# A graph network's output stage: eight slots for row and delta-row tiles, all turns written out, sums of row statistics in PSUM

**Trace summary.** How to read it: one execution, slowest core, us unless ns; L and a number is a source line. 1 busy time by engine, 2 the same in 40 slices (tenths; PEclk the granted TensorE clock), 3 DMA queues, 4 the chain that set the end, 5 groups by cost and what they waited for, 6 DMA issues and landing times. The chain is left out here.

```text
span 1781.1 us, 27251 instructions
## 1 busy us (share of the span) xinstructions
PE 1393.6 (78%) x7121; PEld 1009.1 (57%) x7121; DVE 1346.1 (76%) x5582; ACT 851.5 (48%) x2253; POOL 1107.8 (62%) x1198
## 2 busy tenths in 40 slices
PE   1778877877885773853999999999999858788772
PEld 0555555655663663742666666666666536666561
DVE  6477768577677977942787878888788939898983
ACT  2476666444454652630333333333333316777774
POOL 3767766777777777775446666666666534544440
PEclk9887787899987555555999999999999968888886
DMA  3667678767754983632344444444434326788872
GB/s 102 207 206 235 206 223 251 251 209 220 233 185 151 292 287 105 209 134 70 83 120 119 125 132 131 121 123 133 132 110 141 124 110 226 266 270 264 267 252 87
DMA packets 215600, 316.64 MB, mean 178 GB/s; under 512 B 27002, under 2 KB 131782, under 8 KB 215472
## 3 DMA queue, kind: packets, MB, share of 16 engines
q1 hardware_dynamic: 169496, 207.29, 37.6%
q0 software_dynamic: 31488, 56.69, 12.1%
q10 hardware_dynamic: 14488, 51.22, 7.2%
HBM read 168.82 MB, written 154.13 MB: 181 GB/s over the span
## 5 line engine op out<-in xcount | busy, mean ns | idle before, releaser
L674 POOL DMA_INDIRECT gathered_f<-in_x,gather_idx x392 | 374.1, 954 | 164.3 <-issue 111.8
L1404 PE MATMUL ps_p_g<-bases_sb_g,gathered_t_g 128*128 128x512 f32 x784 | 374.8, 599 | 1.4 <-DVE odd_g L1633 0.9
L1633 DVE SCALAR_TENSOR_TENSOR even_g<-ps_p_g,coef,even_g 128x128 f32<-128x128 f32 x588 | 201.5, 343 | 107.6 <-ACT odd_g L1485 107.0
L1317 POOL DMA_INDIRECT delta_table<-rows,scatter_idx x197 | 198.4, 1007 | 120.5 <-DVE rows L1628 67.0
L1332 POOL DMA_INDIRECT gathered_g<-x_table,gather_idx x196 | 188.9, 964 | 119.7 <-PE ps_t_g L1387 61.7
L2010 POOL TENSOR_TENSOR rows<-rows,a_all_o 128x256 f32<-128x256 f32 x196 | 140.7, 751 | 178.1 <-DMA rows<-delta_table 154.7
L683 POOL DMA_INDIRECT x_table<-rows,scatter_idx x197 | 201.3, 1022 | 65.7 <-issue 62.2
L1484 ACT ACTIVATE even_g<-ps_p_g,coef 128x128 f32<-128x128 f32 x196 | 72.1, 368 | 323.5 <-PE ps_p_g L1404 302.6
L1633 DVE SCALAR_TENSOR_TENSOR odd_g<-ps_p_g,coef,odd_g 128x128 f32<-128x128 f32 x588 | 199.6, 340 | 0.0
L1404 PEld LDWEIGHTS ps_p_g<-bases_sb_g,gathered_t_g 128*128 128x128 f32 x784 | 133.5, 192 | 99.9 <-issue 87.1
L1408 PEld LDWEIGHTS ps_g_g<-xg_g 128*128 128x128 f32 (+1 forms) x784 | 118.8, 192 | 94.8 <-issue 93.8
(11 more groups left out here) (353 smaller groups left out, 2985.7 us busy)
## 6 DMA issues: line engine op xcount, KB each, us to landing
sums_table<-rows SPq DMA_DIRECT2D x98, 256.0 KB, 4.9
xin_f<-in_x SPq DMA_DIRECT2D x48, 512.0 KB, 4.1
x_table<-xin_f ACTq DMA_DIRECT2D x48, 512.0 KB
delta_table<-rows SPq DMA_DIRECT2D x48, 512.0 KB
xg_g<-x_table SPq DMA_DIRECT2D x48, 512.0 KB
rows<-x_table SPq DMA_DIRECT2D x48, 512.0 KB, 4.8
rows<-delta_table SPq DMA_DIRECT2D x48, 512.0 KB, 6.5
out<-rows ACTq DMA_DIRECT2D x48, 512.0 KB, 6.4
```

The lines of the kernel that those rows point to most:

```text
L674: nc.gpsimd.indirect_dma_start(out=ends[:, s, e, j, :], out_offset=None, in_=m["x"][:, :], in_offset=bass.IndirectOffsetOnAxis(ap=gather_i ...
L1317: nc.gpsimd.indirect_dma_start(out=m["delta_table"][:, :], out_offset=bass.IndirectOffsetOnAxis(ap=scatter_idx[:, col:col + 1], axis=0), i ...
L1404: mm(ps_p[:, j % 2, half, :, :], ends_t[:, i % 2, j * P:(j + 1) * P], bases_sb[:, half * 512:(half + 1) * 512], start=True, stop=True).the ...
L1633: return stt(out, ps_p[:, j % 2, b // 4, b % 4, :], coef[:, t, b:b + 1], out, ALU.mult, ALU.add)
```

**Starting point.**

- time, median of 3 runs: 1784.62 us (1781.64 to 1787.77)
- the profiled execution: 1782.81 us, span 1781.1 us
- VectorE (DVE) busy over the span: 1346.1 us (76%)
- TensorE (PE) busy over the span: 1393.6 us (78%)
- first VectorE operation of the output stage's turns: at 1469.78 us
- last VectorE operation: at 1764.49 us
- DMA, 1500 to 1740 us: 62.85 MB, mean 262 GB/s

**Reference program.**

```python
    ft = accum * norm
    ft = ft + w_bias + x @ w_loop
    mu = jnp.mean(ft, axis=0)
    var = jnp.mean((ft - mu) ** 2, axis=0)
    ft = bn_gamma * (ft - mu) / jnp.sqrt(var + EPS) + bn_beta
    return jax.nn.relu(ft)
...
x = _layernorm(x + _L1_gnn_ref(x, ...), axis=-1)

def _layernorm(x, axis=-1, eps=1e-05):
    m = jnp.mean(x, axis=axis, keepdims=True)
    v = jnp.var(x, axis=axis, keepdims=True)
    return (x - m) / jnp.sqrt(v + eps)
```

**Patch.** The x1 and delta tiles get eight slots each instead of four; the load of turn t waits for turn t - 8, and the semaphores that go with these tiles are eight too. All engines run the 49 turns as straight code, no loop. The row statistics are put together in another way: one tensor_reduce over the two halves of what bn_stats wrote gives the sums of means and of squared deviations, into a PSUM tile; the difference of means is made twice, once into SBUF and once into PSUM; its square is one operation on the two; the variance goes to an SBUF tile of its own. Apart from `tensor_reduce` and the reciprocal, which read one operand, each of these operations and the shift reads one operand from SBUF and one from PSUM. The reciprocal comes behind both parts of bn_stats, and the shift waits for it on a semaphore of its own.

```diff
@@ -44,6 +44,7 @@
 STEP_EVERY = 2
 EARLY_STEPS = (NG - FIRST_STEP) // STEP_EVERY + 1
 DRAIN = 4
+DEEP = 8
 FILL = 8
 SMALL_STEPS = NG + 2
 FETCH_AT = NG - 5
@@ -1787,6 +1788,31 @@
                 .then_inc(s_var, 1)
 
 
+def output_stats_steps(nc, st, part, diff, var, x, n):
+
+    tt, stt = nc.vector.tensor_tensor, nc.vector.scalar_tensor_tensor
+    halves = st.rearrange("p n (h k) -> p n k h", h=2)
+
+    def rows(a, b):
+        for j in range(a, b):
+            last = nc.vector.bn_stats(st[:, j, :], x[:, j, :])
+        return last
+
+    def sums():
+        return nc.vector.tensor_reduce(part[:, 0:2, :].rearrange("p k n -> p n k"), halves[:, :, 1:3, :], AX.X, ALU.add)
+
+    def differences():
+        stt(diff, st[:, :, 4], -2.0, part[:, 0, :], ALU.mult, ALU.add)
+        return stt(part[:, 2, :], st[:, :, 4], -2.0, part[:, 0, :], ALU.mult, ALU.add)
+
+    def square():
+        return stt(diff, diff, D / 4.0, part[:, 2, :], ALU.mult, ALU.mult)
+
+    def finish():
+        return tt(var, diff, part[:, 1, :], ALU.add)
+    return rows, sums, differences, square, finish
+
+
 def output(nc, m):
 
     rows, ident = m["rows"], m["ident"]
@@ -1806,7 +1832,7 @@
 
             return rows[:, 4 * CH * n:(4 * n + slots) * CH, :].rearrange("p (s j) d -> p s j d", s=slots)
 
-        x1, delta, z, y = space(0, 4), space(1, 4), space(2, 4), space(3, 4)
+        x1, delta, z, y = space(0, DEEP), space(2, DEEP), space(4, 4), space(5, 4)
         split_f = sb("split_f", [3, 2 * D])
         split_b = sb("split_b", [3, 3, 2 * D], BF16)
         a_row = sb("a_row", [3, D])
@@ -1817,46 +1843,50 @@
         w_scaled = sb("w_scaled", [D, D])
         x1_t = sb("x1_t", [P, 2, CH * P])
         st = sb("st", [P, 4, CH, 6])
-        mv = sb("mv", [P, 4, 3, CH])
+        diff = sb("diff", [P, 4, CH])
+        var = sb("var", [P, 4, CH])
         sd = sb("sd", [P, 4, CH])
         rstd = sb("rstd", [P, 4, CH])
         shift = sb("shift", [P, 4, CH])
         ps_t = ps("ps_t", [P, 2, G * P])
         ps_u = ps("ps_u", [P, 2, CH, D])
         ps_a = ps("ps_a", [P, 512])
+        ps_m = ps("ps_m", [P, 512])
+        mv = ps_m[:, 0:4 * CH * 3].rearrange("p (s k j) -> p s k j", s=4, k=3)
         turned, turned_sb, lin = (sems(n) for n in ("turned", "turned_sb", "lin"))
-        x_in, x_used, d_in, d_scaled, zed, sd_ready, scale_ready, normed, x_out = (
-            sems(n, 4) for n in ("x_in", "x_used", "d_in", "d_scaled", "zed", "sd_ready", "scale_ready",
-                                 "normed", "x_out"))
-        s_add, s_relu, s_stat, s_rows, s_sqrt, s_sqrt_done, s_a, s_bc, s_ready, s_tail = (
-            sems(n, 1)[0] for n in ("add", "relu", "stat", "rows", "sqrt", "sqrt_done", "a", "bc", "ready", "tail"))
+        x_in, x_used, d_in, d_scaled = (sems(n, DEEP) for n in ("x_in", "x_used", "d_in", "d_scaled"))
+        zed, sd_ready, scale_ready, normed, x_out = (
+            sems(n, 4) for n in ("zed", "sd_ready", "scale_ready", "normed", "x_out"))
+        s_add, s_relu, s_stat, s_rstd, s_rows, s_sqrt, s_sqrt_done, s_a, s_bc, s_ready, s_tail = (
+            sems(n, 1)[0] for n in ("add", "relu", "stat", "rstd", "rows", "sqrt", "sqrt_done", "a", "bc", "ready", "tail"))
         block = c.enter_context(nc.Block())
         STATS = 4
 
         @block.sync
         def _(sp):
             def load(t):
-                s4, u4 = t.slot(4), t.uses(4)
-                sp.wait_ge(x_used[s4], u4)
-                sp.dma_start(x1[0:t.np, s4, :, :], m["x1_table"][ds(t.g * CHUNK, t.np * CH), :]
-                             .rearrange("(p j) d -> p j d", j=CH)).then_inc(x_in[s4], 16)
-                if not t.starts:
-                    sp.wait_ge(s_add, 2 * (t.g - 3))
-                sp.dma_start(delta[0:t.np, s4, :, :], m["delta_table"][ds(t.g * CHUNK, t.np * CH), :]
-                             .rearrange("(p j) d -> p j d", j=CH)).then_inc(d_in[s4], 16)
-            in_turns(sp, load)
+                s8, u8 = t.g % DEEP, t.g // DEEP
+                if u8 > 0:
+                    sp.wait_ge(x_used[s8], u8)
+                sp.dma_start(x1[0:t.np, s8, :, :], m["x1_table"][ds(t.g * CHUNK, t.np * CH), :]
+                             .rearrange("(p j) d -> p j d", j=CH)).then_inc(x_in[s8], 16)
+                if u8 > 0:
+                    sp.wait_ge(s_add, 2 * (t.g - DEEP + 1))
+                sp.dma_start(delta[0:t.np, s8, :, :], m["delta_table"][ds(t.g * CHUNK, t.np * CH), :]
+                             .rearrange("(p j) d -> p j d", j=CH)).then_inc(d_in[s8], 16)
+            each_turn(load)
 
         @block.tensor
         def _(pe):
             mm = nc.tensor.matmul
 
             def turn_rows(t):
-                s, u, s4, u4 = t.slot(), t.uses(), t.slot(4), t.uses(4)
-                pe.wait_ge(x_in[s4], 16 * (u4 + 1))
+                s, s8 = t.slot(), t.g % DEEP
+                pe.wait_ge(x_in[s8], 16 * (t.g // DEEP + 1))
                 for h in range(2):
                     pe.wait_ge(turned_sb[h], t.g)
                     for j in range(G):
-                        last = nc.tensor.transpose(ps_t[:, h, j * P:(j + 1) * P], x1[:, s4, h * G + j, :], ident[:, :])
+                        last = nc.tensor.transpose(ps_t[:, h, j * P:(j + 1) * P], x1[:, s8, h * G + j, :], ident[:, :])
                     last.then_inc(turned[h], 1)
 
             def body(t):
@@ -1879,7 +1909,7 @@
             mm(ps_a[:, 0:D], m["ones_row"][:, :], a_row[0:1, :], start=True, stop=True).then_inc(s_bc, 1)
             turn_rows(Turn(0, 0))
             pe.wait_ge(s_ready, 1)
-            in_turns(pe, body)
+            each_turn(body)
 
         @block.scalar
         def _(act):
@@ -1894,7 +1924,7 @@
             def deviation(t):
                 s4, u4 = t.slot(4), t.uses(4)
                 act.wait_ge(zed[s4], u4 + 1)
-                nc.scalar.activation(sd[:, s4, :], mv[:, s4, 1, :], ACT.Sqrt, bias=m["eps_col"][:, :],
+                nc.scalar.activation(sd[:, s4, :], var[:, s4, :], ACT.Sqrt, bias=m["eps_col"][:, :],
                                      scale=1.0 / D).then_inc(sd_ready[s4], 1)
 
             def normalise(t, j0, j1):
@@ -1924,7 +1954,7 @@
             act.wait_ge(s_sqrt, 1)
             nc.scalar.activation(r[:, 1, :], r[:, 0, :], ACT.Sqrt).then_inc(s_sqrt_done, 1)
             turned_out(Turn(0, 0))
-            in_turns(act, lambda t: step(t, t.prev(), t.prev() and t.prev().prev()), peeled=2)
+            each_turn(lambda t: step(t, t.prev(), t.prev() and t.prev().prev()))
             step(None, LAST, LAST.prev())
             normalise(LAST, 0, CH)
             for s in range(4):
@@ -1947,6 +1977,11 @@
             link(nc.vector.tensor_copy(a_all[:, :], ps_a[:, 0:D]))
             tt(w_scaled[:, :], m["wloop_sb"][:, :], a_all[:, :], ALU.mult).then_inc(s_ready, 1)
 
+            def steps_of(t):
+                s4 = t.slot(4)
+                return output_stats_steps(nc, st[:, s4, :, :], mv[:, s4, :, :], diff[:, s4, :], var[:, s4, :],
+                                          z[:, s4, :, :], CH)
+
             def step(t, p):
 
                 halves = [slice(h * G, (h + 1) * G) for h in range(2)]
@@ -1955,63 +1990,66 @@
                     stat = LoopChain(dve, s_stat, STATS, p.g)
                     stat.n = 1
                     stat.wait(1)
-                    parts, finish = row_stats_steps(nc, st[:, q4, :, :], mv[:, q4, :, :], P, z[:, q4, :, :], CH)
+                    _, sums, differences, square, finish = steps_of(p)
                 if t:
                     s, u, s4, u4 = t.slot(), t.uses(), t.slot(4), t.uses(4)
+                    s8, u8 = t.g % DEEP, t.g // DEEP
                     add = LoopChain(dve, s_add, 2, t.g)
                     dve.wait_ge(lin[s], u + 1)
                     dve.wait_ge(normed[s4], u4)
-                    dve.wait_ge(d_scaled[s4], u4 + 1)
-                    add(tt(z[:, s4, halves[0], :], ps_u[:, s, halves[0], :], delta[:, s4, halves[0], :], ALU.add),
+                    dve.wait_ge(d_scaled[s8], u8 + 1)
+                    add(tt(z[:, s4, halves[0], :], ps_u[:, s, halves[0], :], delta[:, s8, halves[0], :], ALU.add),
                         wait=False)
                 if p:
-                    stat(parts[1](), wait=not t)
+                    stat(sums(), wait=not t)
                 if t:
-                    add(tt(z[:, s4, halves[1], :], ps_u[:, s, halves[1], :], delta[:, s4, halves[1], :], ALU.add),
+                    add(tt(z[:, s4, halves[1], :], ps_u[:, s, halves[1], :], delta[:, s8, halves[1], :], ALU.add),
                         wait=False)
                 if p:
                     stat.wait(2)
-                    stat(parts[2](), wait=not t)
+                    stat(differences(), wait=not t)
                 if t:
                     add.wait(1)
-                    stt(z[:, s4, halves[0], :], z[:, s4, halves[0], :], 0.0, x1[:, s4, halves[0], :], ALU.max, ALU.add)\
```

(41 more changed lines are left out.)

**Outcome.** New time over old: 0.9939, so faster.

The changed kernel takes 0.9939 of the time before (95% interval 0.9915 to 0.9963): faster by 0.6%, some 11 us (7 to 15), where 31 us were forecast. The medians are 1778.17 us (1762.32 to 1812.86) and 1782.86 us before (1776.21 to 1787.77), 13 runs each. The changed kernel's runs lie much farther apart, and go with the granted TensorE clock of the whole execution: 0.860 in the fastest, 0.836 in the slowest.

A forecast was written before the change was run, and what follows sets the result against it. VectorE was taken to bound the output stage, with the DMA engines limiting the gain. Statistics 16, seams 6 and tail 9 us sum to 31 us, 1784.6 to 1753 us, range 1733 to 1775; faster 0.88.

The forecast's parts named there:

- statistics made in PSUM: Small row-statistics operations in the output stage: with an operand in PSUM they escape 20 us of stretching; 16 us counted.
- the loop's seams: Between loop passes of the output stage: of 10 us of VectorE's "issue" idle time, 6 us counted as gain.
- the tail: End of the output stage: eight slots issue the last loads four turns, some 22 us, earlier; 9 us gained.
- The forecast's strongest case against itself: Fetching written-out code adds 34 us, seams' 6 us and half the statistics' gain lost: about 1802 us; slower 0.05.
- The DMA engines' bound: Limit on the output stage's gain: 1.57 MB a turn needs at least 4.8 us at 325 GB/s, full share.

**Why the prediction was right in its direction and wrong in its size.**

It forecast 31 us: 16 from statistics made in PSUM, 6 from the loop's seams (the places where one pass ends and the next begins), 9 from the tail (VectorE's waits for the last tiles). Measured were some 11 us (ratio 0.9939, 0.9915 to 0.9963).

**The main cause.** The tail's 9 us came whole. But the eight slots brought a stall at the start of the stage, which the forecast had put at nothing and which took about as much away; the seams' 6 us were read from waits of another origin; and of the statistics' 16 us about half came. The stall: VectorE's first operation with two SBUF operands lasted 13.43 us, not 2.59, because GpSimd had eight delta tiles to multiply in one run of 21.89 us, not four in 11.00.

What each is worth can be read where TensorE's clock is steady. Six matmuls a turn whose result nobody reads, in a place where TensorE idles, kept its granted clock at 1.00 for nearly the whole stage (more on this below). With them in place, from the stage's first addition to VectorE's last operation:

| kernel, each with the six matmuls | this stage, one trace each | ratio of its time to the kernel before |
|---|---|---|
| before the change | 283.7 us | 0.9921 (0.9890 to 0.9952) |
| changed | 273.4 us | 0.9856 (0.9810 to 0.9902) |
| changed, GpSimd held back in the first turns | 260.9 us | 0.9821 (0.9807 to 0.9836) |
| the same, with the statistics as before | 269.6 us | 0.9858 (0.9819 to 0.9898) |

Without the stall the change takes 22.8 us from the stage: 10.1 are the tail (waits of 9.3 and 0.8 us in the first of these traces), 8.7 the statistics, and some 4 are left for written-out turns and depth together. The stall takes 12.5 of them back, and 10.3 remain, about what was measured. Timed, the first three rows give 18 us without the stall and 12 with it. These times are coarser: the intervals of the last three rows overlap, and in the traces the stage begins anywhere from 1469.78 to 1483.09 us, though the change touches nothing ahead of it. So the sum is shown to the size of its terms, not to the microsecond.

**The tail (9 us): right.** The last loads are issued four turns sooner, and VectorE's waits of 7.57 and 1.48 us are gone. With four slots put back alone they returned (8.4 and 0.8 us). That kernel took 1.0073 (1.0012 to 1.0134) of the time before, some 24 us more than the changed one; what the rest of this comes from is open.

**The seams (6 us): the step that failed was the reading of "issue" as a cost of the loop.** "Issue" marks waits for which the profile shows no cause. They stood at turns 4, 21, 23, 35, 37 and 43, and VectorE's loop passes begin at multiples of four from 8 on (those of TensorE, GpSimd and SyncE at 4). They were TensorE's slow turns: with six useless matmuls a turn in TensorE's idle place, which kept its clock at full speed, the kernel before, loops and all, showed no such wait but the tail's. No run put the loops back alone; the 4 us left above are what remains for them and the depth. The forecast's strongest case against itself, that written-out code stalls every turn while it is fetched and PSUM operands are slow, did not show either: after the change the waits marked "issue" before a turn's first addition are 0.4 us in all, and the small operations with one PSUM operand take 0.15 to 0.17 us, what the old ones took undisturbed.

**The statistics (16 us): the mechanism was right, the size was off.** Operations with one SBUF and one PSUM operand are no longer stretched (the shift takes 0.166 us, not 0.323). With the clock held up and GpSimd held back, putting the old statistics and their order back alone lengthened the stage by 8.7 us, and the kernel by 7 (0.9821 to 0.9858, the intervals overlapping). The forecast did let the two large operations take over some waiting; they took half, 0.30 of 0.60 us a turn. It overlooked that the reciprocal and the shift now stand one behind the other at the turn's end: a turn without any collision or wait takes 4.74 us after the change and 4.55 before, 0.19 us or 9 us in 49 turns. The Trainium skill, in "SBUF — State Buffer", section "Who interferes with whom", says that a VectorE instruction with at most one SBUF input, outside the modes that use two ports, doesn't contend with GpSimd, and that one with two SBUF inputs contends with a GpSimd instruction that reads SBUF; the trace agrees on both (0.166 us for the shift, 1.048 us for the first large operation, where 0.68 is undisturbed).

**What the prediction did not have: the start.** It treated the depth as a matter of the end. GpSimd runs ahead as far as the slots let it, and in the changed kernel VectorE pays for its head start. Held back in the first turns, GpSimd left VectorE's operation at 0.86 us. With TensorE's clock held up this was worth 12.5 us of the stage and about 6 us of the time (0.9856 to 0.9821, the intervals overlapping). In the kernel as it is the stage in the trace was 11.6 us shorter too (291.6 us for 303.2), but timed nothing of it was left (0.9953, 0.9923 to 0.9983, beside 0.9939); why is open.

**What bounds the stage.** The prediction said VectorE, from one stretch of the kernel before in which it was busy 37.81 of 40 us. That stretch was a favourable one, with a granted TensorE clock of 0.91; in the 40 us ahead of it VectorE worked 35.41 us, at a clock of 0.80:

```profile
1620.00:1660.00 40.00, 32.20 (x168) 24.64 (x169) 35.41 (x125) 29.91 (x74) 20.10 (x28) 0.80 0.83 269
```

VectorE bounds the turns at the full clock (39.18 of 40 us busy after the change, mostly 5.2 us a turn). In the others TensorE idles until ScalarE has copied the transposes, its granted clock falls from 1.00 to about 0.5, and its work for a turn grows until VectorE waits over 3 us. The six useless matmuls a turn in that idle place took the changed kernel to 0.9856, the kernel before to 0.9921: the fallen clock costs each some 0.8%, 14 to 15 us. So it is not the change's own and does not explain why 11 us came of 31: between the two kernels with these matmuls the change is worth 0.9856/0.9921, 0.7%, much as without them. In the two traces without them VectorE's idle time before the first addition, the stage's start left out, is 42.1 us after and 32.4 before, though 9 us of tail had gone from it: part of the time freed on VectorE became waiting in slow turns. How much, timed, was not measured. The Trainium skill, in "TensorE: Matmul & The Clock Gate", section "HAM oscillation — how this bites in real kernels", tells of a TensorE that waits between groups of matmuls, there for a DMA, and starts the next group throttled each time; the trace agrees in part, with 12 of 45 turns over 6.6 us after the change, not every one, and none once the waits were filled.

**The DMA engines' bound** (4.8 us a turn, from 325 GB/s at full share) was not reached: in the changed kernel's steady turns, between 1660 and 1700 us, they stood at a share of 0.85 and 300 GB/s. Nor is 325 GB/s the most they move: at the start of that kernel's stage, with loads alone, it was 393 GB/s at a share of 1.00:

```profile
1460.00:1480.00 20.00, 17.29 (x86) 13.78 (x87) 11.66 (x17) 3.58 (x6) 15.35 (x23) 0.66 1.00 393
```

**Open.** Why executions of one kernel differ in how many turns fall to the half clock, why holding GpSimd back shows in the trace and not in the time while the clock is unsteady, and why the kernel with four slots is so much longer, was not settled.

**What to carry to other kernels.**

Before counting what a busier engine saves, list its longest turns one by one with the granted clock beside them: where TensorE has idled and its clock has fallen, the time freed elsewhere becomes waiting, and filling TensorE's idle place with useless matmuls is a cheap test of it. Deeper buffers also let the producer run ahead in one piece at the start; look at what that run shares with the consumer, and try holding it back there. An operand moved to PSUM frees a VectorE operation from waiting for GpSimd, but the next one with two SBUF operands takes over part of the waiting.

**What the runs showed of the hardware.**

A VectorE operation with two SBUF operands could be kept out by a whole run of GpSimd's multiplications at the stage's start: in four traces it ended 0.5 to 0.6 us behind the run's end and took 2.59 and 2.54 us (runs of sixteen), 13.43 and 14.38 us (runs of thirty-two); in the longer cases that is some twenty multiplications of 0.68 us. That a run is unbroken is not enough for it. In two other traces the operation got in between the multiplications of the first run: with GpSimd held back (0.86 us), and in the kernel before with the useless matmuls (1.04 us, and 2.4 us before the run's end). Later in the stage it waits for less than one of them, 1.1 to 1.3 us long instead of 0.68, even inside an unbroken run of thirty-six (29.25 us). What makes the difference was not tried.

Work that nobody reads made a kernel faster: 294 small matmuls took 0.8% off (0.9939 to 0.9856, and the kernel before to 0.9921).
